# A fourth PSUM bank for the score ring of two attentions, one bank for the mix

**Trace summary.** The page is one execution under the profiler, slowest core; times in us unless marked ns, Lnnn a source line. Parts: engine busy times, 40 slices in busy tenths (PEclk is TensorE's granted clock), DMA queues, the critical chain, the costliest instruction groups (busy, mean ns, idle before and its releaser), DMA issues. The chain is left out here.

```text
span 1592.0 us, 21391 instructions
## 1 busy us (share of the span) xinstructions
PE 1123.6 (71%) x6057; PEld 710.5 (45%) x6058; DVE 1060.9 (67%) x1795; ACT 495.7 (31%) x957; POOL 573.4 (36%) x596
## 2 busy tenths in 40 slices
PE   7435556999408795555897987698938788867970
PEld 3212144777204673122455545576624334446860
DVE  6999965783686657998886784410345878745454
ACT  3423321333411352332211201333303346622430
POOL 0046623553565113663000042033430632205746
PEclk9779976999758997998999998899978879986995
DMA  5164337997330503432400162323520140048944
GB/s 192 31 251 145 132 107 220 313 309 273 91 89 20 140 4 132 151 139 97 158 1 0 55 145 40 104 86 111 157 81 1 37 125 3 4 148 241 334 134 122
DMA packets 139682, 195.87 MB, mean 123 GB/s; under 512 B 35632, under 2 KB 99138, under 8 KB 138316
## 3 DMA queue, kind: packets, MB, share of 16 engines
q1 hardware_dynamic: 94908, 144.01, 28.5%
q0 software_dynamic: 12704, 29.36, 6.4%
q10 hardware_dynamic: 31984, 21.44, 4.7%
HBM read 142.80 MB, written 31.72 MB: 110 GB/s over the span
## 5 line engine op out<-in xcount | busy, mean ns | idle before, releaser
L165 POOL TENSOR_SCALAR rstd<-moments 128x4 f32<-128x4 f32 x24 | 6.5, 272 | 399.4 <-DVE moments L148 399.4
L177 PE MATMUL psum<-w_ident,h 128*128 128x128 f32 x144 | 29.9, 389 | 111.4 <-DVE h L155 111.4
L558 PE MATMUL psum<-l1s_read,w_ident 128*128 128x512 f32 x128 | 65.0, 632 | 53.4 <-DVE l1s_read L623 53.4
L558 PE MATMUL psum<-l0s_read,w_ident 128*128 128x512 f32 x128 | 65.0, 631 | 53.2 <-DVE l0s_read L623 53.2
L1918 DVE TENSOR_REDUCE l3x_neg<-psum 128x2 f32<-128x512 f32 x128 | 80.8, 683 | 20.8 <-PE psum L1788 20.7
L546 POOL TENSOR_TENSOR l1s_drive<-l1s_du,l1s_bc 128x1024 f32<-128x1024 f32 x32 | 75.3, 2354 | 35.3 <-DVE psum L619 35.3
L546 POOL TENSOR_TENSOR l0s_drive<-l0s_du,l0s_bc 128x1024 f32<-128x1024 f32 x32 | 75.3, 2353 | 35.3 <-DVE psum L619 35.3
L1893 ACT ACTIVATE l3x_work<-psum 128x512 f32<-128x512 f32 x128 | 72.6, 599 | 47.4 <-PE psum L1811 47.2
L1028 POOL DMA_INDIRECT l0f_x<-l0f_h_rows,l0f_token_now x56 | 62.7, 1119 | 55.2 <-PE psum L1152 40.2
L177 PEld LDWEIGHTS psum<-w_ident,h 128*128 128x128 f32 x144 | 25.0, 200 | 118.0 <-DVE h L155 115.7
L1162 PE MATMUL psum<-l0f_w_in,l0f_xT 128*128 (+1 forms) x224 | 77.4, 469 | 0.0
(11 more groups left out here) (640 smaller groups left out, 3105.8 us busy)
## 6 DMA issues: line engine op xcount, KB each, us to landing
l0f_w_in<-in_l0f_w_in SPq DMA_DIRECT2D x56, 352.0 KB
l0s_bc<-l0s_scratch SPq DMA_DIRECT2D x16, 1024.0 KB, 5.2
l1s_bc<-l1s_scratch SPq DMA_DIRECT2D x16, 1024.0 KB, 5.1
l3f_w_in<-in_l3f_w_in SPq DMA_DIRECT2D x32, 384.0 KB
l0f_w_down<-in_l0f_w_down SPq DMA_DIRECT2D x56, 176.0 KB
l2f_w_in<-in_l2f_w_in SPq DMA_DIRECT2D x24, 352.0 KB
l0f_y_rows<-l0f_y ACTq DMA_DIRECT2D x56, 128.0 KB, 4.5
l3f_w_down<-in_l3f_w_down SPq DMA_DIRECT2D x32, 192.0 KB
```

Source lines behind the costliest of these rows:

```text
L177: ins = nc.tensor.transpose(m.psum[:, at:at + P], m.h[:, t, k * P:(k + 1) * P], m.ident[:])
L558: ins = nc.tensor.matmul(m.pair(2 + c)[:, cols], lhsT=m.ident[:], rhs=rhs[:, cols], start=start, stop=stop, skip_group_check=True)
```

**Old kernel.**

| what | value |
|---|---|
| median of 3 runs | 1597.41 us (1597.08 to 1599.62) |
| profiled execution, its own time | 1593.85 us |
| its span in the trace | 1592.0 us |
| TensorE matmul busy | 1123.6 us, 71% |
| VectorE busy | 1060.9 us, 67% |
| ScalarE busy | 495.7 us, 31% |
| first to last maximum, layer two (64 heads) | 525.9 to 584.2 us |
| first to last maximum, layer four (128 heads) | 1272.8 to 1387.0 us |

**Reference program.**

```python
# layer two: q, k, v from layernorm(x), rotary tables applied to q and k
scores = jnp.einsum('bhqk,bhsk->bhqs', q, k) / jnp.sqrt(dk)
scores = jnp.where(causal, -jnp.inf, scores)
attn = jax.nn.softmax(scores, axis=-1)
out = jnp.einsum('bhqs,bhsv->bqhv', attn, v).reshape(B, S, H * dk)
x = x + jnp.einsum('bsf,df->bsd', out, wo)
...
# layer four: q from layernorm(x), k and v from ctx, axial rotation
logits = jnp.einsum('bqhd,bkhd->bhqk', q, k) * scale
w = jax.nn.softmax(logits, axis=-1)
attn = jnp.einsum('bhqk,bkhd->bqhd', w, v)
x = x + attn.reshape(b, n, N_HEADS * HEAD_DIM) @ Wout + bout
```

**Change tried.** The list of slots now gives each slot a bank and the slot that last used that bank. Up to and with step 16 (layer two) or 17 (layer four) the banks are 0, 1 and 2 as before; past it bank 7 joins them, and a slot takes the bank that has gone longest without use. TensorE waits until the bank's last user is emptied. The mix writes bank 6 alone, and waits until ScalarE has copied the mix before. Nothing is computed otherwise than before.

```diff
--- before.py
+++ after.py
@@ -1625,6 +1625,14 @@
         self.neg_loaded = m.neg_sems[tag]
 
         self.slots = [x for s in range(self.n + 40) for x in self.slots_of(s)]
+        early = sum(len(self.slots_of(s)) for s in range(self.LAG + self.sides))
+        self.turn_bank, self.turn_after, used = [], [], {}
+        for at in range(len(self.slots)):
+            ring = (0, 1, 2) if at < early else (0, 1, 2, 7)
+            bank = min(ring, key=lambda b: used.get(b, -1))
+            self.turn_bank.append(bank)
+            self.turn_after.append(used.get(bank, -1))
+            used[bank] = at
 
     def slots_of(self, s):
 
@@ -1765,9 +1773,9 @@
 
         def room(kind, i):
             at = self.slot(kind, i)
-            if at >= 3:
-                pe.wait_ge(self.turn_emptied, at - 2)
-            return self.bank(at % 3)
+            if self.turn_after[at] >= 0:
+                pe.wait_ge(self.turn_emptied, self.turn_after[at] + 1)
+            return self.bank(self.turn_bank[at])
 
         def natural(i):
             b, base, tile, h = self.head(i)
@@ -1821,9 +1829,9 @@
 
         def mix(quad):
             pe.wait_ge(self.exp_done, (quad + 1) * self.QUAD)
-            if quad >= 2:
-                pe.wait_ge(self.mixed_ready, quad - 1)
-            out = self.bank(6 + quad % 2)
+            if quad:
+                pe.wait_ge(self.mixed_ready, quad)
+            out = self.bank(6)
             for j in range(self.QUAD):
                 for kt in range(2):
                     i = quad * self.QUAD + j
@@ -1897,7 +1905,7 @@
                 act.wait_ge(self.mixed_filled, quad + 1)
                 if quad >= 4:
                     act.wait_ge(self.turn_filled, self.slot("out", (quad - 4) // 2) + 1)
-                nc.scalar.activation(self.mixed[quad % 4], self.bank(6 + quad % 2)[:, 0:S],
+                nc.scalar.activation(self.mixed[quad % 4], self.bank(6)[:, 0:S],
                                      ACT.Copy).then_inc(self.mixed_ready, 1)
 
     def vector(self, dve, before_last):
@@ -1910,7 +1918,7 @@
                     before_last()
                 at = self.slot(kind, i)
                 dve.wait_ge(self.turn_filled, at + 1)
-                bank = self.bank(at % 3)
+                bank = self.bank(self.turn_bank[at])
                 if kind == "max":
                     k, hl = divmod(i, self.BLOCK)
                     if hl == 0 and k >= 2:
```

**Forecast.** Layer four was taken to decide, TensorE and VectorE stopping each other with neither full; 5.8 us of waits removed less 1.9 us given back is 3.9 us, so 1597.4 - 3.9 = 1593.5 us, range 1589.5 to 1597.5.

**After the run.** The edit hardly moved the run time (-0.25%).

The changed kernel takes 1593.85 us, median of 20 runs (1588.21 to 1597.05), beside 1597.17 us for the kernel before (20 runs, 1592.03 to 1601.42). The ratio is 0.9975, with a 95% interval of 0.9965 to 0.9984: 4.0 us less, 2.6 to 5.6. The medians alone differ by 3.3 us, inside that interval.

A forecast was written before the change was run, and what follows sets the result against it.

The forecast's parts named there:

- a small gain from layer four: Layer four's attention: 3.9 us less, all on the path; chance 0.54 of faster by over 0.2%.
- The step that VectorE would carry one more reduction across the mix: Layer four: a fourth bank lets VectorE carry one more reduction, 0.63 us, into the mix.
- the term: Layer four: TensorE's 3.4 and 2.4 us of waits for reductions with the ring full, 5.8 us, can be removed.
- the sum: Layer four's gain, 5.8 - 1.9 = 3.9 us, taken from 1597.4 us gives 1593.5 us.
- The loss that was expected: Layer four: VectorE's deeper queue makes the negated maxima later against TensorE, giving back an estimated third of the gain, 1.9 us.
- The cost that was put at nothing: Single mix bank: costs nothing at this pace, since ScalarE's copy ends 1.17 us before the next mix starts.
- No gain beyond some tenths: Layer two: TensorE is busy 32.1 of 35 us, so at most some tenths are to be won.

**Why the prediction came out right, and which step of it failed.**

**Time and direction.** Forecast were 1593.5 us and a small gain from layer four; measured are 1593.85 us, ratio 0.9975 (0.9965 to 0.9984), 4.0 us. The main cause is that VectorE ran dry less often in layer four: the idle time ahead of its 128 reductions fell from 20.8 to 14.8 us while the reductions cost 80.9 us as before (80.8), and the time from first to last maximum fell from 114.2 to 108.3 us. With the change in layer four alone the kernel has a ratio of 0.9977 and 109.0 us there; with the change in layer two alone 0.9988 (0.9967 to 1.0009) and 114.1 us.

**How the bank helps.** The step that VectorE would carry one more reduction across the mix, and TensorE wait less for reductions, was right, but the traces give it only about half of the effect. With bank 7 given only to the turns that share the ring (negated maxima, mixed heads, finished batches), and the maxima left with three banks, the stage took 111.5 us, 2.7 us of the gain. Each of those turns had held one of three banks. The other half came only where the maxima had four banks to use. The halves are rough, since the single bank for the turns had a wait of its own (1.8 us in 70 us, 0.6 us in the kernel before).

**The size of the term.** The prediction took TensorE's waits for reductions before the first scores and before the turn of the negated maxima, 3.4 + 2.4 = 5.8 us, as what would go. The stage did gain 5.9 us, but the terms don't match. The wait before the first scores went. The one at the turn of the negated maxima stayed and grew, from 2.1 us in 7 cases to 3.6 us in 9 in 70 us of steady work. What shrank most was left out of the sum: the weight loads of the first scores waited 9.1 + 3.7 us for VectorE in 70 us before and 4.1 + 0.4 us after. They are hidden in part under the matmuls, and their idle time without a named releaser grew from 2.1 to 5.9 us, so these totals can't be added to the sum; VectorE's own idle time, 20.8 us against 14.8, gives the gain directly.

**The loss that was expected and did not show.** A third of the gain, 1.9 us, was to be given back because the negated maxima come later on their way through GpSimd, a turn on TensorE and the DMA. The stage shows no such loss: it gained 5.9 us, where the sum without this term has 5.8. The waits on this way did grow a little. In 70 us of steady work TensorE stood still for the DMA that brings the negated maxima for 1.1 and 2.0 us in the two traces with four banks and GpSimd's full work, and for 0 to 0.8 us in the three with three banks. What they cost the stage isn't shown apart. Shortening the way did not win it back: with GpSimd's work cut from four operations to one, some 0.9 us less by the starts of those operations, the ring of four took 108.2 us (108.3 and 109.0 us with the full work), and the wait at the turn was 3.6 us in 9 cases (3.6 in 9 and 3.2 in 8). The ring of three took 113.1 us, so the bank was worth 4.9 us there and 5.2 to 5.9 us with the full work. The turn waits for a bank, which VectorE must empty.

**The cost that was put at nothing.** The single mix bank was to cost nothing, since ScalarE's copy ended 1.17 us ahead of the next mix. Up to the last maximum that held: with one mix bank and the ring of three the stage took 114.0 us (114.2 before). Behind the last maximum it did not. There the last mix waits for ScalarE, which makes the last exponentials before it copies the mix ahead: 0.62 us in layer four after the change, where before the two mixes ran one behind the other. The same happens in layer two. From the last maximum to the first addition of the result to x the traces with one mix bank take 0.6 us longer in layer four (18.9 to 19.1 us against 18.3 to 18.4) and 0.8 us longer in layer two (18.8 us against 18.0), 1.4 us in all. The kernel with one mix bank and the ring of three took 1597.38 us, ratio 1.0007 (0.9987 to 1.0026), which agrees with that and would not show it alone.

**How the sum came out near.** Of the 5.9 us up to the last maximum of layer four, 5.3 us reached the LayerNorm behind the attention (146.2 to 140.9 us from the first maximum). Less the 0.8 us of layer two that is 4.5 us, beside the 4.0 us of the ratio, whose interval is 2.6 to 5.6 us. So the forecast gain of 3.9 us was near by luck: a loss of 1.9 us that did not show stood in the place of 1.4 us that the single mix bank costs, behind a first term of 5.8 us, of which only 3.4 us belonged to a wait that went.

**Layer two.** No gain beyond some tenths was expected there, since TensorE is busy for 32.1 of 35 us. None shows, and the single mix bank costs the 0.8 us above. With the change in layer two alone the ratio is 0.9988 (0.9967 to 1.0009), which excludes a steady loss of 2.6 us (1.0016). The trace of the changed kernel shows just that loss, 60.9 us against 58.3, behind a DMA wait of 3.1 us after which the granted clock was 0.51. The same fall, 0.50 and 60.9 us, came in a kernel whose layer two was untouched, and shorter ones (a mean of 0.66 and 0.67 over 5 us) in two more. Whether the change makes the fall more frequent isn't settled: it came in two of two traces with it and in three of six without, and the interval of the times leaves room for a loss of up to 1.4 us.

**What to carry to other kernels.**

When one ring of buffers serves both a fast stream and rare side products, each side product takes a place out of the ring just when the stream needs it; a bank spared elsewhere can be worth more in that ring, as here: 5.2 to 5.9 us won for 1.4 us lost. Read what the spared bank costs at the end of the stage too: the mix's reader had finished 1.17 us ahead in steady work, and came too late by 0.6 us at the last mix. Read the gain of a deeper ring from the idle time of the engine that empties it, summed over the stage, and not from the filler's matmul waits alone: here these waits and the gain had nearly the same size, 5.8 and 5.9 us, though one of the two waits grew. And where the gain is a quarter of a per cent, compare the stages of the traces and take the sign from many timed runs, since here the two profiled spans pointed the other way by 3.1 us.

**What the runs showed of the hardware.**

The same stall can end at either clock. Behind waits of TensorE for the same DMA in layer two, which lasted 2.4 to 3.1 us in the eight traces, the granted clock from 555 to 560 us was 1.00 (before, 2.8 us; change in layer four alone, 3.1 us) or about a half (change in layer two alone, 2.9 us; whole change, 3.1 us), that is 2.4 GHz or 1.2 GHz, and the stage took 58.0 to 58.4 or 60.7 to 60.9 us. In two more traces, with stalls of 2.8 and 3.0 us, it was at a half for a shorter time, and the stage took 59.5 and 59.7 us. The length of the stall alone doesn't tell which. The Trainium skill, "TensorE: Matmul & The Clock Gate", section "HAM oscillation — how this bites in real kernels", describes how a DMA wait of TensorE can throttle its clock, so that the matmuls behind it start cold; the traces after the change agree, with 46 matmuls in 5 us in place of 76.

A name in the chain of waits can also mislead: the trace after put 4.7 us of weight-load waits at the turn of the negated maxima down to GpSimd, and taking 0.9 us of GpSimd's work away left the matmul's wait there at 3.6 us, and the weight load's idle time at 6.1 us with no engine named.
